# Pairwise products of 26 embeddings: pairs of samples in two 64-column halves of the PE array, and all transposes of a tile ahead of its products

### What is the reference?

```python
NUM_FEATURES, EMB_DIM, BATCH, DENSE_DIM = 26, 128, 16384, 128
_IU, _JU = np.triu_indices(NUM_FEATURES, k=1)
emb = sparse_features.reshape(BATCH, NUM_FEATURES, EMB_DIM)
gram = jnp.einsum('bfd,bgd->bfg', emb, emb)
interactions = gram[:, _IU, _JU]
return jnp.concatenate([sparse_features, interactions, dense_features], axis=1)
```

### What was edited?

Each product of four samples becomes two products of two samples: 64 columns are held and 50 are streamed, and the results of the two go to partitions 0 to 63 and 64 to 127 of PSUM. Half of a tile's products now fit one PSUM buffer of two banks, so that ACT copies 32x400 elements at a time, 8 copies a tile for 16 before. PE first does all four chunks of transposes of tile u+1 and then both halves of the products of tile u. VectorE's program keeps its order.

```diff
-    gchunks = QUAD // GCHUNK
-    PER_BANK = GCHUNK // 2
+    HALVES = 2
+    PAIR = 2
+    PER_HALF = QUAD // HALVES
+    PER_BANK = PER_HALF // 2
...
-            def products(g, u, c):
+            def products(g, u, h):
                 emb = emb_t[u % 2]
-                if c == 0:
+                if h == 0:
                     for b in range(2):
                         pe.wait_ge(gathered[b], START + (g * SLOTS + (u + 1)) * (TC // 2))
-                pe.wait_ge(gram_moved[c % 2], START + (g * SLOTS + u) * (GC // 2) + c // 2)
-                for j in range(GCHUNK):
-                    q = c * GCHUNK + j
-                    n = NQUAD * NL
-                    at = gram_ps[c % 2][:, j // PER_BANK, (j % PER_BANK) * n:(j % PER_BANK + 1) * n]
-                    last = nc.tensor.matmul(at, emb[:, q, :, :].rearrange("d i f -> d (i f)"), emb[:, q, :, 0:NL], start=True, stop=True)
+                pe.wait_ge(gram_moved[h], START + g * SLOTS + u)
+                for j in range(PER_HALF):
+                    q = h * PER_HALF + j
+                    n = PAIR * NL
+                    for k in range(NQUAD // PAIR):
+                        i = k * PAIR
+                        at = gram_ps[h][i * QUAD:(i + PAIR) * QUAD, j // PER_BANK, (j % PER_BANK) * n:(j % PER_BANK + 1) * n]
+                        last = nc.tensor.matmul(at, emb[:, q, i:i + PAIR, :].rearrange("d i f -> d (i f)"),
+                                                emb[:, q, i:i + PAIR, 0:NL], start=True, stop=True)
                 last.then_inc(gram_done[u % 2], 1)
 
             def group(g, last):
                 for u in range(SLOTS):
-                    for c in range(max(TC, GC)):
-
-                        if c < TC and not (last and u == SLOTS - 1):
+                    if not (last and u == SLOTS - 1):
+                        for c in range(TC):
                             turn(g, u + 1, c)
-                        if c < GC:
-                            products(g, u, c)
+                    for h in range(HALVES):
+                        products(g, u, h)
...
             def turn_blocks(g, u):
-
-                for b in range(2):
-                    dve.wait_ge(gram_moved[b], START + (g * SLOTS + (u + 1)) * (GC // 2))
-
+                for h in range(HALVES):
+                    dve.wait_ge(gram_moved[h], START + g * SLOTS + u + 1)
                 dve.wait_ge(packed[u % 2], START + earlier(g, u))
...
-                    for c in range(GC):
-                        act.wait_ge(gram_done[u % 2], START + earlier(g, u) * GC + (c + 1))
-                        if c == 0:
-
+                    for h in range(HALVES):
+                        act.wait_ge(gram_done[u % 2], START + earlier(g, u) * HALVES + (h + 1))
+                        if h == 0:
                             act.wait_ge(gram_read[u % 2], START + earlier(g, u))
                         for i in range(NQUAD):
                             part = slice(i * QUAD, (i + 1) * QUAD)
-                            src = gram_ps[c % 2][part, :, 0:PER_BANK * NQUAD * NL].rearrange(
-                                "g b (q i f) -> g b q i f", q=PER_BANK, i=NQUAD)[:, :, :, i, :]
-                            dst = gram[u % 2][part, :, c * GCHUNK:(c + 1) * GCHUNK].rearrange(
+                            src = gram_ps[h][part, :, 0:PER_BANK * PAIR * NL].rearrange(
+                                "g b (q i f) -> g b q i f", q=PER_BANK, i=PAIR)[:, :, :, i % PAIR, :]
+                            dst = gram[u % 2][part, :, h * PER_HALF:(h + 1) * PER_HALF].rearrange(
                                 "g f (b q) -> g b q f", b=2)
                             last = nc.scalar.copy(dst, src)
-                        last.then_inc(gram_moved[c % 2], 1)
+                        last.then_inc(gram_moved[h], 1)
```

More of the change, by code:

```diff
@@ L29 @@
 TCHUNK = 8
-GCHUNK = 8
 BANK = 512
@@ L47, in interactions_kernel @@
     tchunks = [(f, min(TCHUNK, NF - f)) for f in range(0, NF, TCHUNK)]
-    gchunks = QUAD // GCHUNK
-    PER_BANK = GCHUNK // 2
-    TC, GC = len(tchunks), gchunks
-    assert TC % 2 == 0 and GC % 2 == 0
+    TC = len(tchunks)
+    HALVES = 2
+    PAIR = 2
+    PER_HALF = QUAD // HALVES
+    PER_BANK = PER_HALF // 2
+    assert TC % 2 == 0 and PER_BANK * PAIR * NL <= BANK
     sparse_t = sparse.rearrange("(t p) n -> t p n", p=P)
@@ L183, in gather @@
                 if c == 0:
-                    dve.wait_ge(gram_done[u % 2], START + earlier(g, u) * GC)
+                    dve.wait_ge(gram_done[u % 2], START + earlier(g, u) * HALVES)
                 dve.wait_ge(turned, (g * SLOTS + u) * TC + (c + 1))
```

### What did one profiled run look like?

The page is one execution under the profiler, slowest core; times in us unless marked ns, Lnnn a source line. Parts: engine busy times, 40 slices in busy tenths (PEclk is TensorE's granted clock), DMA queues, the critical chain, the costliest instruction groups (busy, mean ns, idle before and its releaser), DMA issues.

```text
span 1301.8 us, 31898 instructions
## 1 busy us (share of the span) xinstructions
PE 1275.4 (98%) x11520; PEld 1269.9 (98%) x11520; DVE 629.1 (48%) x642; ACT 1048.4 (81%) x2064; POOL 438.8 (34%) x3206
## 2 busy tenths in 40 slices
PE   7999999999999999999999999999999999999994
PEld 7999999999999999999999999999999999999994
DVE  4445545544544454455445445544554455455441
ACT  4888888888888888888888888888888888888884
POOL 1333333333333343333333333333333333333333
PEclk9999999999999999999999999999999999999997
DMA  9799999999999999999999999999999999999965
GB/s 394 291 356 377 359 354 382 364 374 359 363 372 365 369 366 367 366 360 375 365 367 364 361 383 353 376 364 351 380 361 376 358 366 369 365 371 364 371 259 189
DMA packets 53520, 466.13 MB, mean 358 GB/s; under 512 B 4352, under 2 KB 20736, under 8 KB 20736
## 3 DMA queue, kind: packets, MB, share of 16 engines
q1 hardware_dynamic: 53504, 465.91, 93.5%
HBM read 226.49 MB, written 247.79 MB: 364 GB/s over the span
## 4 chain that ended last, share of the span: by engine, by line
PE 97%; DMA 1%; ACT 1%; POOL 0%; DVE 0%; issue 0%; ACTq 0%; POOLq 0%; DVEq 0%
PE gram_ps L156 69%; PE turned_ps L141 28%; DMA row_buf<-sparse_dram 1%; ACT gram L232 1%; POOL row_buf L252 0%; DVE emb_t L187 0%; DVE gram_rows L195 0%; ACTq L58 0%; POOLq L58 0%; ACTq L219 0%; DVEq L194 0%; POOLq L249 0%
## 5 line engine op out<-in xcount | busy, mean ns | idle before, releaser
L232 ACT COPY gram<-gram_ps 32x200 f32<-32x200 f32 x2048 | 1027.9, 502 | 211.7 <-PE gram_ps L156 188.6
L156 PE MATMUL gram_ps<-emb_t 128*128 128x100 f32 x8192 | 989.5, 272 | 0.4 <-ACT gram L232 0.4
L156 PEld LDWEIGHTS gram_ps<-emb_t 128*128 128x128 f32 x8192 | 954.8, 192 | 5.3 <-ACT gram L232 4.1
L252 POOL COPY row_buf<-gram_rows 128x25 f32<-128x25 f32 (+24 forms) x3200 | 438.1, 202 | 850.1 <-DVE gram_rows L195 850.1
L187 DVE COPY emb_t<-turned_ps 128x1024 f32<-128x1024 f32 (+1 forms) x512 | 507.8, 1011 | 196.8 <-PE turned_ps L141 196.8
L141 PE MATMUL turned_ps<-ident,row_buf 128*128 128x128 f32 x3328 | 448.2, 273 | 8.9 <-DMA row_buf<-sparse_dram 7.9
L141 PEld LDWEIGHTS turned_ps<-ident,row_buf 128*128 128x128 f32 x3328 | 382.1, 145 | 9.2 <-issue 7.8
L195 DVE STREAM_TRANSPOSE gram_rows<-gram 128x800 f32<-128x800 f32 x128 | 129.5, 1012 | 460.6 <-ACT gram L232 460.6
L232 ACT ACT_TABLE_LOAD x16 | 20.5, 1283 | 26.6 <-PE gram_ps L156 26.6
L207 DVE MEMSET emb_t<- 128x768 f32 x2 | 1.4, 698 | 1.3 <-PEq L265 1.2
L242 POOL TENSOR_SCALAR_AFFINE_SELECT ident<-ident 128x128 f32<-128x128 f32 x1 | 0.3, 293 | 1.8 <-DVE emb_t L207 1.8
## 6 DMA issues: line engine op xcount, KB each, us to landing
out_dram<-row_buf SPq DMA_DIRECT2D x128, 1826.5 KB, 6.8
row_buf<-sparse_dram SPq DMA_DIRECT2D x128, 1664.0 KB, 10.4
out_dram<-dense_dram SPq DMA_DIRECT2D x16, 512.0 KB, 13.0
```

The lines of the kernel that those rows point to most:

```text
L156: last = nc.tensor.matmul(at, emb[:, q, :, :].rearrange("d i f -> d (i f)"), emb[:, q, :, 0:NL], start=True, stop=True)
L232: last = nc.scalar.copy(dst, src)
L252: last = nc.gpsimd.tensor_copy(row_buf[:, u, at:at + NL - f], gram_rows[u % 2][:, f, f + 1:NF])
```

### What were the times without the change?

| what | value |
|---|---|
| time, median of 3 (lowest to highest) | 1303.47 us (1302.84 to 1303.52) |
| span of the profiled execution | 1301.8 us |
| busy: PE, PE weight loads, DVE, ACT, POOL | 1275.4, 1269.9, 629.1, 1048.4, 438.8 us |
| chain that ended last: PE products L156, PE transposes L141 | 69%, 28% of the span |
| DMA queue's packets, share of 16 engines | 93.5%, at 364 GB/s of HBM traffic |
| granted TensorE clock | 9 tenths or more in all slices but the last |
| PE products, matmul records | 8192 (64 a tile, two for each product) |
| VectorE's block transposes waiting for ACT's copies | 460.6 us in 128 waits |
| ACT's copies waiting for PE's products | 188.6 us in 333 waits |

### What was expected?

PE bounded the kernel before (97% of the chain); the new order closes a loop. Halves at once: 1.9 + 5.7 + 4.0 = 11.6 us a tile, 1490 us; in turn: 6.8 + 7.0 = 13.8, 1770 us. Forecast 1530 us, range 1430 to 1800.

### What happened to the run time?

New time over old: 1.4795, so slower.

The kernel after takes 1928.36 us (median of 4 runs, 1927.31 to 1929.50); the kernel before took 1303.49 us. The ratio is 1.4795, with a 95% interval of 1.4774 to 1.4816: 625 us slower. A tile costs 1926.3 / 128 = 15.05 us for 10.17.

The account below looks back on a forecast made before the run.

Parts of the forecast that it names:

- the reason given for it: PE, ACT and VectorE: the new order closes a loop through copies, block transpose and gathers; 6.8 us without products on PE.
- the two halves of the array work at least partly at once: PE's products: held likelier than not; a tile's products then take about 3.5 to 4.2 us, against 7.0 us in turn.
- halves at once: Case for PE's products in which ACT is the late one: 11.6 us a tile, in all 1490 us.
- start of products to first copy: PE's products up to the first half, with halves at once: 1.9 us.
- eight copies, to the block transpose: ACT's larger copies, about 0.71 us each by the slope of VectorE's gathers: eight take 5.7 us.
- block transpose to next products, with handing over: VectorE and PE: block transpose 1.0, two gathers 2.3, last two transposes 0.2, handing over 0.5: 4.0 us.
- The slope: VectorE's gathers, 1206 and 425 ns for 1024 and 256 elements, used to price one larger ACT copy at 0.71 us.
- The clock: PE's gaps of over 3 us a tile could lower the granted clock, adding to either case; no size given.
- The way to the other side: Halves at once and larger copies hardly above 0.50 us: loop about 9.8 us, 1260 us; chance of faster 0.11.

### Why was the prediction right in its side and its mechanism, and too low by 400 us?

The forecast was 1530 us with a range of 1430 to 1800; measured were 1928 us, 128 us above the range. Slower, with a chance of 0.87, was right, and so was the reason given for it. What failed was the sum, in three terms: the copies were priced too low, and the lower clock and the starts of passes had no price at all.

**The main cause of the outcome** is the order of work: all transposes of a tile ahead of its products. PE's last transposes need a gather by VectorE; in VectorE's program that gather stands behind the block transpose of the tile before, and that one waits for all of ACT's copies of the products just done. PE, ACT and VectorE then work one after the other. The prediction said this, and three runs show it. The order alone, put into the kernel before, makes 1961 us of 1303. The old order, put into the kernel after, makes 1392 us of 1928. And with PE's order left as in the change, moving one block transpose behind two gathers on VectorE makes 1288 us of 1928. Neither products in halves nor larger copies are slow by themselves, as the 1288 us show; that the old order with them still takes 7% more than the kernel before goes with the starts of passes below.

**That the two halves of the array work at least partly at once** was held likelier than not, and was right. A tile's 128 records of products take 3.94 us at nearly the full clock, 31 ns each, where the 64 records of before took 110 ns each, 7.0 us. The Trainium skill ("TensorE: Matmul & The Clock Gate", section "LDWEIGHTS (loading the stationary operand)") gives the load as columns / 1.2 ns. For 128 columns that is 107 ns, which the 110 ns of the trace before bear out; for 64 columns the same formula gives, as an estimate, 53 ns, 6.8 us a tile if loads took turns. The 3.94 us lie well below, in line with what "TensorEngine Tiling (Array Packing)" of the Trainium skill says under "Key Properties", that different tiles can load weights and multiply in parallel. No run here sends all products to one half, so this is read from the rate and not isolated.

**What failed were the sizes of the loop's terms.** For halves at once the prediction's sum had 11.6 us a tile, 1490 us in all; the forecast lay a little above it. The trace after gives, over the tiles outside pass starts (14.4 us each):

| step of the loop | forecast, us | measured, us |
|---|---|---|
| start of products to first copy | 1.9 | 3.0 |
| eight copies, to the block transpose | 5.7 | 6.9 |
| block transpose to next products, with handing over | 4.0 | 4.5 |
| start of a pass, spread over 8 tiles | 0 | 0.5 |

- *The copies.* The sum took the cost of more elements from VectorE's gathers, 1.02 ns each. ACT's own pair of sizes is 502 ns for 200 and 835 ns for 400 elements a partition, 1.67 ns an element. Eight copies are 6.7 us for 5.7, and with their hand-overs 1.2 us a tile more, some 150 us in all. The slope was lent by another engine.
- *The clock.* The prediction named it and put no price on it. The clock fell to 0.50 (1.2 GHz) after PE had stood for 5.35 us, and stayed low through the last ten transposes (2.33 us; 1.50 us at the full clock) and often into the products (first copies 3.0 us after the start on average, 2.2 in tiles at the full clock). Together that is up to 1.6 us a tile, by estimate about 200 us. Adding transposes into the gap gave tiles of 12.8 us where the clock held, but did not shorten the kernel (1929 us), since 2.0 us of the gap stayed and pass starts grew longer. So the price of the clock is read from single tiles; no run recovered it whole.
- *The starts of passes.* The sum had no such term. Every eighth tile takes 18.4 us on average, some 4 more than the rest, 65 us in all. PE's transposes there wait for nothing that the profile shows (118 us in 15 pauses, 7.9 us each, where the gap of an ordinary tile is 5.2 to 5.5; one of 7.8 us before), and all 26 then pass at a mean clock of 0.50 to 0.72. ScalarE's table load, 1.28 us once a pass, comes on top; with the new order alone in the kernel before, PE makes no such pause and the eighth tile takes 16.7 us for 14.9. The pause goes with the length of PE's loop: it holds 8 x (26 + 128) = 1232 matmuls for 8 x (26 + 64) = 720, and the instruction queue moved 187 packets for 11, in the trace exactly 12 in every pass, one of them landing 1.6 to 2.0 us before PE goes on. With 32 transposes a tile added in the gap the loop grows to 1488 matmuls, the packets to 219 and the long tile to 21.1 us. So PE's program is fetched anew in each pass; that the pause is the time of this fetch is likely, but no run isolates it: loops of half the length, meant to, moved 9 packets in all but ended in waits for loads (3854 us).

These three terms, 1.2 + 1.6 + 0.5 us, take 11.6 to 14.9 us; the trace shows 14.8 between block transposes, and some 29 us of start and end beside the 128 tiles. At the full clock the other parts of the sum were right within some 0.3 us each.

**The way to the other side** named in the prediction, copies that cost hardly more when doubled, did not occur. But about that time was within reach of the same products and copies in another way: with the loop opened, by the block transpose moved behind two gathers, the kernel took 1288 us at the median of four runs (1271 to 1305), at best 2.5% less than before and at worst no less.

### What carries over to other kernels?

Before an order is changed on one engine, write down the in-order program of each other engine and follow one round: what does the first stalled instruction need, and what stands ahead of it there? Here one block transpose in VectorE's queue decided between 1928 and 1288 us. Take the cost of a longer instruction from the same engine's own sizes where the trace has two, and else bound it by doubling the whole (0.50 to 1.00 us here, with 0.84 measured). When a forecast puts a gap of several microseconds a tile into PE, price the lower clock for the work just behind the gap, as a term of the sum and not as a remark.

### What did the hardware show beyond that?

- At the full clock products of 64 held and 50 streamed columns in alternating halves pass at 31 ns a record, against 110 ns with 128 held and 100 streamed: the wanted blocks are the same, twice the records take 0.56 of the time. The change from 128-column transposes to these products shows as 0.17 us each time, 0.33 us at half the clock.
- ACT's copy of 32x400 from PSUM takes 835 ns, with 16 copies of 32x200 at 502 ns replaced by 8: 8.0 us a tile become 6.7. The Trainium skill ("ScalarE: Activation LUTs", section "What ACT_TABLE_LOAD costs") gives 0.833 ns an element for an activation; the two sizes here differ by 1.67 ns an element, and the measurement decides.
- With a loop of 1232 matmuls PE stops at every pass start even when it is otherwise kept fed: about 6 us of pause, and 17.2 us for the tile where the others take 9.6 (half the clock behind the pause and ScalarE's table load are in that). With a loop of 720 in the same order there is no pause (9.7 to 10.2 us at all eight places). The sign is the instruction queue: 12 packets in every pass for none.
- PE stood for 2.6 us in an ordinary tile with the new order alone, and for 5.2 to 5.5 us in the kernel after. Behind the longer gap the last transposes passed at a granted clock of about 0.50 in 119 of 126 tiles, behind the shorter one in 15 of 126.
